# Routed-expert layer: two tiles transposed earlier, ranks after the first up products, two experts' high parts later

## The edit

Four things move. The transposed rows of tiles 0 and 1 go to two PSUM banks of their own (`banks[0]`, `banks[1]`) and not both to `tokens_ps`; the total of the last batch is written to `banks[1]`. On TensorE both transposes come ahead of the last `route_logits`, and `slot_up(0)` ahead of `ranks` and `totals`; the warming products between them, 28 of them, are gone. ScalarE and VectorE make the high and low parts of tiles 0 and 1 ahead of the last rows and the last choice, and VectorE runs the first gated product ahead of the late part of the tile table. ScalarE makes the high parts of expert 1 behind the gate's exponential of batch 0, and those of expert 2 behind the relus of batch 1; the chosen expert's high part now follows the first expert of each group. One padding store moves from SP to ScalarE's queue.

```diff
--- before.py
+++ after.py
@@ -96,11 +96,15 @@
         expert_ps = small[:, 96:96 + E]
         ytok_ps = tokens_ps[:, 0:TPB * D].rearrange("p (t d) -> p t d", d=D)
 
-        total_ps = [small[0:1, 64:64 + E], banks[0][0:1, 0:E]]
+        total_ps = [small[0:1, 64:64 + E], banks[1][0:1, 0:E]]
 
         u1_ps = [cond_out[:, p, 0:BANK] for p in range(2)]
         u3_ps = [cond_out[:, p, BANK:] for p in range(2)]
-        hT_ps, y_ps, xT_ps = banks[0], [banks[1], small], tokens_ps
+        hT_ps, y_ps = banks[0], [banks[1], small]
+
+        def xT_ps(j):
+
+            return (banks[j] if isinstance(j, int) and j < 2 else tokens_ps)[:, 0:P]
 
         def hidden_bank(g):
 
@@ -232,7 +236,7 @@
 
             return isinstance(j, int) and j < HEAD
 
-        SP_PADS = 6
+        SP_PADS = 5
 
         def pad_slots(eng, experts):
 
@@ -501,13 +505,11 @@
             chosen_wi_hi(1)
             w13_hi_of(0, 0)
             w13_hi_of(0, 1)
-            w13_hi_of(1, 0)
-            w13_hi_of(1, 1)
             gate_exp_of(0)
             x_hi(3)
 
-            BEFORE_RELUS = {1: [2], 2: [5], 3: [7]}
-            BEHIND_RELUS = {1: [3, 4], 2: [6], 3: []}
+            BEFORE_RELUS = {1: [1], 2: [5], 3: [7]}
+            BEHIND_RELUS = {1: [2, 3, 4], 2: [6], 3: []}
             for u in range(1, NU):
                 for e in BEFORE_RELUS[u]:
                     w13_hi_of(e, 0)
@@ -526,18 +528,15 @@
                     relu(u, 1, 1)
                 relu(u, CHOSEN, 0)
                 relu(u, CHOSEN, 1)
-                if u + 1 < NU:
-                    chosen_wi_hi(u + 1)
-                for e in BEHIND_RELUS[u]:
+                for n, e in enumerate(BEHIND_RELUS[u]):
                     w13_hi_of(e, 0)
                     w13_hi_of(e, 1)
+                    if n == 0:
+                        chosen_wi_hi(u + 1)
                 gate_exp_of(u)
-            rows_of(NU - 1)
-            pair_exp_of(NU - 1)
-
             def slot_x_hi(j, p):
                 act.wait_ge(s_tx, j + 1)
-                A(slot_xhi[:, p, :], xT_ps[:, 0:P], ACT.Copy).then_inc(s_sxh, 1)
+                A(slot_xhi[:, p, :], xT_ps(j), ACT.Copy).then_inc(s_sxh, 1)
 
             def silu(j, p, i):
                 act.wait_ge(s_tu1, j + 1)
@@ -557,8 +556,10 @@
                     copy_hT(j - 1, 1 - p)
 
             slot_x_hi(0, 0)
+            slot_x_hi(1, 1)
+            rows_of(NU - 1)
+            pair_exp_of(NU - 1)
             A(gate_sum[:, :], gate_sum[:, :], ACT.Silu)
-            slot_x_hi(1, 1)
             for j in range(HEAD):
                 step(j, j % 2, j)
                 pad_slots(act, range(SP_PADS + j, E)[:1])
@@ -771,10 +772,6 @@
                     w13_lo_of(e)
                 gate(u)
 
-            u = NU - 1
-            combine(u)
-            choose(u)
-
             def padding_rows():
                 dve.wait_ge(s_tot, 2)
                 V.tensor_tensor(pad_row[:, :], total_ps[1], expert_base[:, 0, :], ALU.add).then_inc(s_padrow, 1)
@@ -805,7 +802,7 @@
 
             def slot_x_lo(j, p):
                 dve.wait_ge(s_sxh, j + 1)
-                V.tensor_tensor(slot_xlo[:, p, :], xT_ps[:, 0:P], f32(slot_xhi[:, p, :]), ALU.subtract).then_inc(s_sxc, 1)
+                V.tensor_tensor(slot_xlo[:, p, :], xT_ps(j), f32(slot_xhi[:, p, :]), ALU.subtract).then_inc(s_sxc, 1)
 
             def gated_hidden(j, p, i):
                 dve.wait_ge(s_silu, j + 1)
@@ -831,15 +828,17 @@
                 if not isinstance(n, int) or k >= 2:
                     copy_y(n, k - 2)
 
+            combine(NU - 1)
+            slot_x_lo(0, 0)
+            slot_x_lo(1, 1)
+            choose(NU - 1)
+            count_choices(NU - 1)
             pair_weights(NU - 1)
-            count_choices(NU - 1)
             slots(NU - 1)
-            slot_x_lo(0, 0)
             padding_rows()
-            slot_x_lo(1, 1)
+            step(0, 0)
             early_used()
             late_count()
-            step(0, 0)
             late_past()
             step(0, 1)
             late_experts()
@@ -1044,9 +1043,9 @@
                 gate_logits(u)
                 down(u, CHOSEN, 1)
 
-            def transpose_x(i, turn):
+            def transpose_x(i, turn, j=None):
                 pe.wait_ge(s_tile[i], 16 * turn + 16)
-                tr(xT_ps[:, 0:P], slot_x[:, i, 0:D], ident[:, :]).then_inc(s_tx, 1)
+                tr(tokens_ps[:, 0:P] if j is None else xT_ps(j), slot_x[:, i, 0:D], ident[:, :]).then_inc(s_tx, 1)
 
             def expert_of(j):
                 return pe.value_load(tile_exp[0:1, bass.ds(j, 1)], min_val=0, max_val=E - 1)
@@ -1093,6 +1092,8 @@
                     transpose_x(*slot)
                 elif j + 2 <= HEAD:
                     pe.wait_ge(s_sxc, j + 2)
+                    if j == 0:
+                        pe.wait_ge(s_row, 2 * NU)
                     transpose_x(j + 2, 0)
                 if not isinstance(j, int) or j >= 1:
                     transpose_h(j - 1, 1 - p)
@@ -1124,20 +1125,16 @@
             pe.wait_ge(s_tab, 1)
             expert = {0: expert_of(0)}
             warm(20)
+            transpose_x(0, 0, 0)
+            transpose_x(1, 0, 1)
             route_logits(NU - 1)
-            warm(16)
-            ranks(NU - 1)
-            totals(NU)
-            pe.wait_ge(s_row, 2 * NU)
-            warm(6)
-            transpose_x(0, 0)
-            warm(6)
-            pe.wait_ge(s_sxc, 1)
-            transpose_x(1, 0)
             pe.wait_ge(s_w13ld, 4)
             pe.wait_ge(s_w13l, 4)
             pe.wait_ge(s_w2, 16 * E)
             slot_up(0, 0, expert[0])
+            ranks(NU - 1)
+            pe.wait_ge(s_sxc, 2)
+            totals(NU)
             for j in range(HEAD):
                 if j == HEAD - 1:
                     pe.wait_ge(s_tab, 4)
```

## The computation

```python
def cond(x, label):                    # x: 4 batches x 256 tokens x 128
    s0, s1 = relu(x @ swi[0]) @ swo[0], relu(x @ swi[1]) @ swo[1]
    eo = relu(x @ wi[label]) @ wo[label]          # one of 5 experts per batch, F = 512
    w = softmax(relu(concat(eo[:, 0], s0[:, 0], s1[:, 0]) @ g1) @ g2)
    return eo * w[0] + s0 * w[1] + s1 * w[2]

def ffn(X):                            # 8 experts, H = 512, 2 per token
    topv, topi = top_k(X @ Wg + bg, 2)
    w = softmax(topv)
    xs = X * w                         # one scaled copy per choice
    return X + sum over the two choices of (silu(xs @ W1[e]) * (xs @ W3[e])) @ W2[e]

out = x + ffn(cond(x, labels))
```

## The kernel as it stood

| | |
|---|---|
| median of 3 runs | 140.47 us (137.69 to 142.51) |
| the profiled execution | 137.47 us, span 135.6 us |
| mean granted clock of TensorE | 0.967 |
| TensorE matmuls busy | 113.7 us, 84% of the span, 890 instructions |
| ScalarE, VectorE, GpSimd busy | 65.8, 59.0, 55.8 us |
| HBM read, written | 12.57 MB, 3.52 MB |

### One profiled run, no edit

One profiled execution on the slowest core, in us unless ns is written; L12 is line 12 of the kernel. 1 busy time (PEld: TensorE's weight loads), 2 busy tenths in 40 slices (PEclk: granted clock), 3 DMA queues, 4 the chain that ended last, 5 costly groups with the idle time before them and its releaser, 6 DMA issues.

```text
span 135.6 us, 3054 instructions
## 1 busy us (share of the span) xinstructions
PE 113.7 (84%) x890; PEld 103.5 (76%) x891; DVE 59.0 (44%) x201; ACT 65.8 (49%) x139; POOL 55.8 (41%) x70
## 2 busy tenths in 40 slices
PE   6598984999999999977999789999999999991000
PEld 6498975999999899955688578997889988890000
DVE  0400347625392745463993333453433554330053
ACT  3574648865871770136555435554465554630000
POOL 6120730079647947804704314952234322346000
PEclk9999999999999999999999999999999999999655
DMA  4999999999201001130431111102111122001363
GB/s 97 296 318 302 307 355 385 382 295 313 65 0 63 21 0 60 44 83 20 120 100 43 38 44 39 44 26 46 39 33 37 31 62 63 20 27 44 108 246 118
DMA packets 18434, 16.04 MB, mean 118 GB/s; under 512 B 2272, under 2 KB 14565, under 8 KB 18418
## 3 DMA queue, kind: packets, MB, share of 16 engines
q1 hardware_dynamic: 16976, 13.57, 33.7%
q0 software_dynamic: 1152, 2.13, 4.8%
q10 hardware_dynamic: 290, 0.14, 0.4%
HBM read 12.57 MB, written 3.52 MB: 119 GB/s over the span
## 4 chain that ended last, share of the span: by engine, by line
PE 55%; DMA 13%; DVE 10%; SPq 10%; issue 5%; ACT 4%; POOL 1%; POOLq 0%; ACTq 0%
PE cond_out L944 11%; PE small L1077 5%; PE bank L1068 5%; PE cond_out L888 5%; PE cond_out L886 5%; PE cond_out L887 5%; PE bank L1077 5%; DMA pair_out<-y_sb,wi_raw 4%; DMA w_raw<-in_L_ffn_W 4%; DMA wi_raw<-pair_out 3%; PE bank L886 3%; PE bank L887 2%; PE bank L888 2%; DVE h_sb L813 2%; PE tokens_ps L1049 2%
## 5 line engine op out<-in xcount | busy, mean ns | idle before, releaser
L429 POOL DMA_INDIRECT pair_out<-y_sb,wi_raw x20 | 19.7, 983 | 35.5 <-DVE y_sb L821 32.3
L400 POOL DMA_INDIRECT slot_rows<-rows,slot_u x16 | 16.3, 1016 | 23.3 <-DVE slot_u L691 19.7
L944 PE MATMUL cond_out<-h_sb,wo_sb 128*128 128x128 f32 x192 | 24.6, 279 | 0.3 <-ACT h_sb L471 0.3
L944 PEld LDWEIGHTS cond_out<-h_sb,wo_sb 128*128 128x128 f32 x192 | 22.7, 192 | 0.7 <-issue 0.6
L544 ACT ACTIVATE h_sb<-cond_out,wi_raw 128x512 f32<-128x512 f32 x20 | 13.8, 688 | 18.6 <-PE cond_out L888 18.6
L886 PE MATMUL cond_out<-w_hi,slot_xlo 128*128 x40 | 17.5, 436 | 0.0
L808 DVE TENSOR_TENSOR slot_xlo<-tokens_ps,slot_xhi 128x128 fp32r<-128x128 f32 x20 | 5.8, 290 | 26.2 <-ACT slot_xhi L540 26.2
L886 PE MATMUL bank<-xT_hi,wi_lo 128*128 128x256 f32 x44 | 13.5, 308 | 3.8 <-ACT h_sb L471 2.2
L471 ACT ACTIVATE h_sb<-bank 128x512 f32<-128x512 f32 x22 | 13.0, 595 | 6.2 <-PE bank L888 5.5
L888 PE MATMUL cond_out<-w_hi,slot_xhi 128*128 x40 | 15.8, 395 | 0.0
L813 DVE SCALAR_TENSOR_TENSOR h_sb<-cond_out,wi_raw,h_sb 128x512 f32<-128x512 f32 x20 | 14.9, 744 | 1.9 <-ACT h_sb L544 1.8
(11 more groups left out here) (126 smaller groups left out, 183.2 us busy)
## 6 DMA issues: line engine op xcount, KB each, us to landing
w_raw<-in_L_ffn_W SPq DMA_DIRECT2D x16, 256.0 KB, 5.3
w_sb<-in_L_ffn_W SPq DMA_DIRECT2D x8, 256.0 KB, 6.7
wi_raw<-slot_rows SPq DMA_DIRECT2D x20, 66.0 KB, 1.9
wi_raw<-in_L_cond_wi SPq DMA_DIRECT2D x4, 256.0 KB, 4.8
wo_sb<-in_L_cond_wo SPq DMA_DIRECT2D x4, 256.0 KB, 5.5
wi_raw<-pair_out SPq DMA_DIRECT2D x4, 256.0 KB, 4.1
wi_raw<-in_L_cond_swi SPq DMA_DIRECT2D x2, 256.0 KB, 4.1
wo_sb<-in_L_cond_swo SPq DMA_DIRECT2D x2, 256.0 KB, 4.6
```

The costliest lines, as they stand in the source:

```text
L400: pool.indirect_dma_start(slot_rows[:, :], bass.IndirectOffsetOnAxis(slot_u[:, r:r + 1], 0), rows[:, r, :], None).then_inc(s_rows_out[u == ...
L429: pool.indirect_dma_start(pair_out[:, :], bass.IndirectOffsetOnAxis(slot_x[:, j % STEPS, D:D + 1].bitcast(U32), 0), y_sb[:, j % OUTS, :], ...
L944: ins = mm(o, wo_sb[:, wi_of(u, q), k, :], h_sb[:, q, k * S + h * P:k * S + (h + 1) * P], start=(k == 0), stop=(k == KC - 1))
```

## Forecast, written ahead of the run

The prediction took TensorE to be kept busy by the loop over expert tiles, so gains come from gaps before it. 2.2 + 0.9 = 3.1 us off 140.5 us was given as 137.3 us, range 134.2 to 139.6 us.

## Timing with the edit

Run time went down by 2.9%.

The kernel after took 134.76 us (median of 4, 133.57 to 135.43), the kernel before 139.91 us (median of 4, 137.69 to 142.51). The ratio is 0.9706, 95% interval 0.9656 to 0.9757, so the change is faster by 2.9%, about 4.1 us. The profiled executions are 133.57 us (span 131.8) and 137.47 us (span 135.6).

A forecast was written before the change was run, and what follows sets the result against it.

The forecast's parts named there:

- Two gaps: TensorE's waits in batch 1 and from the last routing products to tile 6's rows, counted at 2.2 and 0.9 us.
- The first term: Batch 1: with expert 1's high parts ahead of the first relu, TensorE's whole 2.19 us wait was to go.
- The second term: Behind the last routing: VectorE's second gated product and first output copy come about 0.9 us earlier, a gain of 0.9 us.
- The step behind it: First tile's up products move ahead of the ranks, roughly 3 us earlier; most becomes a longer wait for tile 6's rows.
- The named cost: Last routing: if tile 1's rows land after 58.49, the transposes hold the routing back by perhaps 0.6 us.
- The other side: Whole kernel 141.5 us: weights' transfers pace either order, the 2.2 us return as another wait; slower by over 2%: 0.04.

## Afterwards

### Why the prediction was right in its direction, and which of its terms were mis-sized

The prediction was 137.3 us, with a range of 134.2 to 139.6 (its own terms, 3.1 us off 140.5, give 137.4). The kernel took 134.76 us, 5.15 us below the kernel before by medians and 4.1 us (2.9%, interval 2.4 to 3.4%) by the ratio, so it lies 0.56 us above the lower end of the range. Two gaps were named, both shrank, and the first carried most of it. The range was drawn wide for the spread of the executions, and not for the clock, which took part in the gain; that the time still fell inside it is in part luck.

**Main cause: a relu no longer waits behind weights that arrive late.** ScalarE took the high parts of expert 2 ahead of the first relu of batch 1. With that order alone changed, the kernel took 135.35 us against 139.28 us, 3.93 us less by medians and about 2.8 us by the ratio (0.9796, interval 0.9767 to 0.9824), which is two thirds of the 4.1 us. With everything else changed and that order left, it took 139.66 us against 139.28 us.

**The first term, 2.2 us, was too small.** The step that failed was to count "the whole 2.19 us", the idle time in one trace. The idle time is what is left between when TensorE got there and when the weights did, and in these traces only the second stayed nearly in place. In the three traces with the old order (the kernel before, the one with only the rest changed, the one with the gap filled) batch 1 began at 18.17, 17.98 and 17.13 us, and its second shared expert's products at 22.04, 22.03 and 21.74. In the six traces with the new order the second start lay 1.70 or 1.71 us behind the first, from 18.96 to 19.81 us. So the order was worth 21.94 less 19.36 us, 2.6 us on the mean of those traces, and 3.00 us between the traces of the kernels before and after. Of the 3.0 us, 0.83 us is an earlier start of batch 1 (18.17 to 17.34): luck of this execution, whose first products waited 0.34 us for weights and not 1.58, while the starts of the two orders spread alike (17.13 to 18.17 and 17.25 to 18.11 us). The old order would have lost most of it in the wait, as it did with the start at 17.13.

**A cost that the prediction left out: half clock behind the wait.** In the one trace of the kernel with only the rest changed, TensorE idled 2.38 us in that place; then the granted clock was 0.50 from 23 to 26 us, the lower of its two levels (1.2 and 2.4 GHz), and from the end of the wait to the next gate's exponential it took 11.17 us, 1.54 us more than the 9.63 us of the trace of the kernel before at full clock. With 32 products that nobody reads put into the gap of the kernel before, its median fell from 139.82 to 136.98 us (ratio 0.9861, interval 0.9779 to 0.9942, about 1.9 us), though in its trace the useful products went on only 0.30 us earlier. That the clock is what the filler acts on is argued and not shown: the unprofiled executions have only a mean clock, 0.945 for the kernel before and 0.958 with the gap filled, and that mean takes in the idle end of the execution. It fits that, of the twenty executions of the kernel before beside the experiments, the ten above 140 us have a mean clock of 0.942 and the ten below 0.952. But the sizes don't add up: 2.6 us for the shorter wait and 1.9 us for the clock would be 4.5 us, where taking the wait away gave 2.8 us by the ratio. How the gain is shared between the wait and the clock stays open. The Trainium skill, "TensorE: Matmul & The Clock Gate", section "Loop structure matters more than you think", says that the loop nest decides whether matmuls stay warm, and names a long DMA wait between them as what breaks it. These traces agree in kind; but the kernel before kept its full clock behind the same wait (2.19 us idle, granted clock 1.00 from 14 to 80 us), so it isn't a fall in each execution.

**The second term, 0.9 us, was near.** Behind the last gate's exponential, VectorE's second gated product came 1.19 us earlier (10.26 us against 11.45), where 0.9 us was forecast, and it was 10.29 us in the kernel with only the rest changed. From that exponential to tile 6's transpose it took 22.59 us before and 21.24 after, 1.35 us less, and 21.14 in the kernel with only the rest changed; the kernel before with its gap filled, which has the old program in this stretch, took 22.03 us, so 0.8 to 1.45 us is what these traces at full clock support. About 0.55 us came back behind it, mostly as a 0.62 us wait for tile 11's rows. In whole executions, the kernel with only the rest changed doesn't resolve the term (139.66 us against 139.28, lowest times 136.03 and 136.71). On top of the moved high parts it does show: with the rest moved too, save that part of the tile table stayed ahead of the first gated product, the kernel took 134.37 us (134.25 to 134.93) on the chip where the moved high parts alone took 135.35 us (135.31 to 136.56), 0.98 us less.

**The step behind it that missed.** The up products were to come roughly 3 us earlier, and most of that was to turn into a longer wait for tile 6's rows. They came 2.97 us earlier behind the exponential (4.25 us against 7.22), but the wait for tile 6 got no longer: 1.28 us where it was 1.45. 1.78 us of the 2.97 were lost already by the second gated product. TensorE now runs the ranks and totals behind the up products and has waits of 0.31 and 0.72 us there, for a wait of 0.23 us before. Nor is it always tile 6: in the second trace of the unchanged kernel after, TensorE waited 0.75 us for tile 5's rows, whose load stood behind the padding stores.

**What carried it.** Before, VectorE idled 1.33 us for the high part of tile 1, which ScalarE made behind the 1.28 us load of the Silu table; after, both tiles' parts are made ahead of the last choice (VectorE idles 1.33 us for them too, at 56.76), the load follows the last exponentials, and VectorE idles 0.64 us for the first silu. The waits that VectorE's rows show between the exponential and its second gated product add up to 3.50 us before and 2.39 us after, 1.11 us of the 1.19. The up products ahead of the ranks are the smaller part: with them behind the ranks and TensorE kept busy the stretch was 21.74 us, 0.50 us more, while that kernel's whole time (135.2 us against 134.34 by medians, ratios 0.9602 and 0.9664) doesn't decide it. That VectorE's and ScalarE's new order makes the rest is read from the traces, not isolated by a run. The Trainium skill, "ScalarE: Activation LUTs", section "What ACT_TABLE_LOAD costs", gives about 1283 ns for the load itself, and the row of 1.28 us agrees; it adds about 1380 ns of drain, while here the last exponential ends at 58.31, the load starts at 58.33 and the next activation at 59.62, 0.01 us behind the load's end, so the measurement decides.

**The named cost.** That the transposes might hold the routing back 0.6 us was too low: TensorE waited 1.16 us for the rows, and the logits came 4.13 us behind the last gate's exponential, not 3.09, so 1.04 us later. The slots came 0.93 us later with it (6.50 us behind the exponential, not 5.57), but the rows of the padding 0.17 us earlier (59.65 less 53.05 against 62.82 less 56.05), and the gated products didn't wait for either. With the clock down, in the second trace of the kernel after, the padding's rows came 8.25 us behind the exponential and not 6.60, and the padding then set when tile 5 could be loaded.

**The other side**, slower because the weights would set the pace in either order, fell: with expert 1 in the place the relu waited for no weights in any of the six traces.

### What to carry to other kernels

Before an engine's in-order program puts preparation ahead of a step that others wait for, ask when that preparation's data arrive: a piece whose weights have landed can stand there, the next one can't. Size the gain from when each side would be ready, not from the idle time of one trace, since an early start upstream disappears in such a wait. And a gap on TensorE can cost more than its length: filling it with products that nobody reads is a cheap way to see whether something beside the wait is lost in it, though not how much of that is the clock.

### What the runs showed of the hardware that was not expected

The same gap was followed by half clock in one trace (2.38 us idle, then 0.50 for three windows of 1 us) and by full clock in another (2.19 us). Around the last routing the clock fell in four of the traces, also in one of the two of the unchanged kernel after, behind idle times such as 1.50 us at 56.78. What it cost there isn't settled: the stretch to tile 6 was 0.43 us longer in the one trace of the kernel after (21.67 us against 21.24, with the clock under 1.00 for about 4 us), and 0.85 or 1.41 us longer in the kernel with only the high parts moved (23.44 us against the 22.59 and 22.03 of the two traces with that program at full clock).

The store of 128 rows to scattered places took 3.90 us in the trace of the kernel before and 2.35 us in that of the kernel after, at the same point of the program, and the load behind it 1.92 and 3.31 us. In the six traces whose wait for tile 6 ended behind this pair the store took 2.34 to 3.90 us and the load 1.82 to 3.37 us, but their sum only 5.53 to 5.92 us. Why a long store goes with a short load isn't shown.
